# Another order of work in the mixture-of-experts stage between two attention runs (one core)

### Which function is being tuned?

```python
c = _layernorm(c + c, g2, b2)                      # B2: c = relu(attention @ Wo2 + bo2)
f = jax.nn.relu(c @ Wf + bf)
x = x + tanh(g_xattn[0]) * _layernorm(c + f, g3, b3)
h = _layernorm(x)                                  # layer 0 feed-forward
sh = _ln(jax.nn.silu(h @ sw1.T + sb1) * (h @ sw2.T + sb2), s_ln_g, s_ln_b)
shared_out = sh @ sw3.T + sb3
x_moe = h[index_b, index_t]                        # 512 rows
expert_scores = sigmoid(x_moe @ eg_w.T + eg_b)     # top1 of 8, weights by softmax with the shared score
z = _ln(jax.nn.silu(h1) * h2, sel_ln_g, sel_ln_b)  # h1, h2: x_moe through each expert
final_out = shared_out.at[index_b, index_t].set(shared_moe_out + expert_moe_out)
x = x + tanh(g_ffn[0]) * final_out
Q = _layernorm(x) @ Wq + bq                        # layer 1 attention: query
```

### What was edited?

Only the list changes; each piece does what it did. In the head the two halves of `SH_up` of chunk 0 stand on both sides of `B2_norm1`, `SH_t` of chunk 1 stands before `B2_h`, the halves of `SH_up` of chunk 1 before `B2_wf` and `B2_norm3`, and `SH_h` of chunk 1 before `SH_t` of chunk 3 (it was behind `SH_up` of chunk 3). `E_sw` stands before the second set of masks (it was behind them). In the query part each chunk's `Q3_x` stands before the `Q3_q` of the chunk ahead of it (it was behind it); VectorE's order there, by `Q3_norm` and `Q3_q`, stays as it was: norms 0 and 1, query 0, norm 2, query 1, norm 3, queries 2 and 3.

```diff
-MOE = (both("B2_o", 3) + both("SH_t", 0) + both("B2_wo", 3) + both("SH_up", 0) + both("B2_norm1", 3) + both("B2_h", 3)
-       + both("SH_t", 1) + [("SH_norm", 0)] + both("B2_wf", 3) + [("SH_h", 0)] + both("B2_norm2", 3) + [("SH_up", 1, 0)]
-       + both("B2_norm3", 3) + [("SH_up", 1, 1)] + both("SH_dn", 0) + both("SH_t", 2) + [("SH_norm", 1), ("G_h",)]
-       + both("SH_up", 2) + both("SH_t", 3) + [("SH_norm", 2)] + both("SH_up", 3) + [("SH_h", 1)] + both("SH_dn", 1)
-       + both("XG_t") + [("GATE",), ("G_b",)] + four("EU", 0) + [("SH_h", 2)] + four("EU", 1) + [("OH_t",)]
-       + both("SH_dn", 2) + [("SH_norm", 3), ("GATE2",), ("G_x",), ("E_bias", 0), ("E_bias", 1)] + four("EU", 2)
-       + [("SH_h", 3), ("E_mul", 0), ("E_mul", 1), ("E_bias", 2)] + [("OB", e) for e in range(NE // 2)] + both("SH_dn", 3)
-       + [("G_s",), ("EU", 3, 0), ("EU", 3, 1), ("E_norm", 0), ("E_mul", 2)] + [("OB", e) for e in range(NE // 2, NE)]
-       + [("EU", 3, 2), ("EU", 3, 3), ("E_bias", 3), ("E_h", 0)] + [("E_mul", 3)] + [("E_mask", 0, e) for e in range(NE)]
-       + [("ED", 0), ("ED", 1), ("E_norm", 1), ("E_h", 1)] + [("E_mask", 1, e) for e in range(NE)]
-       + [("E_sw",), ("E_out", 0), ("E_out", 1), ("ED", 2), ("ED", 3), ("E_out", 2), ("E_out", 3)]
-       + [("Q3_norm", 0)] + both("Q3_x", 0)
-       + [i for c in range(NC) for i in ([("Q3_norm", c + 1)] if c < NC - 1 else []) + both("Q3_q", c)
-          + (both("Q3_x", c + 1) if c < NC - 1 else [])])
+MOE = (both("B2_o", 3) + both("SH_t", 0) + both("B2_wo", 3) + [("SH_up", 0, 0)] + both("B2_norm1", 3) + [("SH_up", 0, 1)]
+       + both("SH_t", 1) + both("B2_h", 3) + [("SH_norm", 0), ("SH_up", 1, 0)] + both("B2_wf", 3) + [("SH_h", 0)]
+       + both("B2_norm2", 3) + [("SH_up", 1, 1)] + both("B2_norm3", 3) + both("SH_dn", 0) + both("SH_t", 2)
+       + [("SH_norm", 1), ("G_h",)] + both("SH_up", 2) + [("SH_h", 1)] + both("SH_t", 3) + [("SH_norm", 2)] + both("SH_up", 3)
+       + both("SH_dn", 1) + both("XG_t") + [("GATE",), ("G_b",)] + four("EU", 0) + [("SH_h", 2)] + four("EU", 1)
+       + [("OH_t",)] + both("SH_dn", 2) + [("SH_norm", 3), ("GATE2",), ("G_x",), ("E_bias", 0), ("E_bias", 1)]
+       + four("EU", 2) + [("SH_h", 3), ("E_mul", 0), ("E_mul", 1), ("E_bias", 2)] + [("OB", e) for e in range(NE // 2)]
+       + both("SH_dn", 3) + [("G_s",), ("EU", 3, 0), ("EU", 3, 1), ("E_norm", 0), ("E_mul", 2)]
+       + [("OB", e) for e in range(NE // 2, NE)] + [("EU", 3, 2), ("EU", 3, 3), ("E_bias", 3), ("E_h", 0), ("E_mul", 3)]
+       + [("E_mask", 0, e) for e in range(NE)] + [("E_norm", 1), ("E_sw",), ("ED", 0), ("ED", 1), ("E_h", 1)]
+       + [("E_mask", 1, e) for e in range(NE)] + [("E_out", 0), ("E_out", 1), ("ED", 2), ("ED", 3), ("E_out", 2), ("E_out", 3)]
+       + [("Q3_norm", 0)] + both("Q3_x", 0) + [("Q3_norm", 1)]
+       + [i for c in range(NC) for i in (both("Q3_x", c + 1) if c < NC - 1 else []) + both("Q3_q", c)
+          + ([("Q3_norm", c + 2)] if c < NC - 2 else [])])
```

### Where does the old version spend its time?

One profiled execution on the slowest core, in us unless ns is written; L12 is line 12 of the kernel. 1 busy time (PEld: TensorE's weight loads), 2 busy tenths in 40 slices (PEclk: granted clock), 3 DMA queues, 4 the chain that ended last, 5 costly groups with the idle time before them and its releaser, 6 DMA issues.

```text
span 2337.4 us, 33497 instructions
## 1 busy us (share of the span) xinstructions
PE 2160.2 (92%) x11786; PEld 826.8 (35%) x11786; DVE 1740.9 (74%) x3304; ACT 1214.6 (52%) x1357; POOL 297.2 (13%) x468
## 2 busy tenths in 40 slices
PE   4859999999989999999999889589999999999898
PEld 2532333333333333333333244323333333332465
DVE  6459888887677989898887557578888888883321
ACT  2323566655544666666664533116666666667111
POOL 2431114212231000000000003200000000000000
PEclk8977999999999999999999899869999999999899
DMA  7875041503014105023001304233005031000100
GB/s 210 193 260 74 2 58 18 71 5 46 22 33 81 22 2 74 1 27 48 2 34 41 64 19 129 81 68 53 2 1 74 2 57 19 1 2 1 41 18 18
DMA packets 96973, 115.34 MB, mean 49 GB/s; under 512 B 11872, under 2 KB 80371, under 8 KB 96435
## 3 DMA queue, kind: packets, MB, share of 16 engines
q1 hardware_dynamic: 95730, 110.37, 23.0%
q0 software_dynamic: 1088, 2.89, 0.5%
HBM read 70.43 MB, written 43.06 MB: 49 GB/s over the span
## 4 chain that ended last, share of the span: by engine, by line
PE 79%; DVE 12%; issue 3%; DMA 2%; ACT 2%; SPq 1%; POOL 1%; POOLq 0%; DVEq 0%; ACTq 0%
PE ps L1378 22%; PE ps L1356 20%; PE ps L1410 18%; DVE mxb L1806 7%; PE ps L1532 4%; PE ps L1289 3%; PE ps L1541 2%; PE ps L1296 1%; PE ps L1238 1%; PE ps L1388 1%; PE ps L1475 1%; PE ps L1246 1%; PE ps L1279 1%; DMA scr_v<-arena 1%; PE ps L1290 1%
## 5 line engine op out<-in xcount | busy, mean ns | idle before, releaser
L1806 DVE TENSOR_REDUCE mxb<-ps 128x1 f32<-128x512 f32 (+4 forms) x2304 | 1355.2, 646 | 141.2 <-PE ps L1356 117.5
L1072 ACT ACTIVATE arena<-ps 128x1024 f32<-128x1024 f32 (+4 forms) x1152 | 1076.7, 985 | 681.5 <-PE ps L1410 679.9
L1356 PE MATMUL ps<-arena 96*128 96x512 bf16 (+2 forms) x2688 | 778.2, 347 | 40.3 <-DVE mxb L1806 26.4
L1410 PE MATMUL ps<-arena 99*128 99x512 bf16 (+3 forms) x2304 | 647.5, 374 | 7.7 <-DMA arena<-scr_m 7.0
L1378 PE MATMUL ps<-arena 128*32 128x512 f32 (+4 forms) x4608 | 598.5, 592 | 3.0 <-POOL arena L919 1.7
L1356 PEld LDWEIGHTS ps<-arena 96*128 96x128 bf16 x2688 | 216.7, 98 | 641.7 <-issue 513.7
L1410 PEld LDWEIGHTS ps<-arena 99*128 99x128 bf16 (+1 forms) x2304 | 213.1, 99 | 246.5 <-ACT arena L1072 36.2
L857 POOL CAST mparts<-mneg 16x128 bf16<-16x128 f32 x48 | 13.5, 281 | 1195.0 <-DVE mneg L1820 1185.0
L1378 PEld LDWEIGHTS ps<-arena 128*32 128x32 f32 (+1 forms) x4608 | 91.1, 108 | 200.4 <-issue 171.6
L1532 PE MATMUL ps<-xT,arena 128*128 128x512 f32 x192 | 85.8, 608 | 1.2 <-ACT xT L1006 1.2
L819 POOL TENSOR_TENSOR rs<-ve,mhalf 128x4 f32<-128x4 f32 (+1 forms) x34 | 35.2, 1035 | 384.7 <-DVE ve L1715 235.4
(11 more groups left out here) (230 smaller groups left out, 1332.3 us busy)
## 6 DMA issues: line engine op xcount, KB each, us to landing
arena<-scr_k SPq DMA_DIRECT2D x72, 256.0 KB, 8.7
arena<-scr_q SPq DMA_DIRECT2D x60, 256.0 KB, 13.1
scr_v<-arena SPq DMA_DIRECT2D x12, 1024.0 KB, 5.7
arena<-scr_v SPq DMA_DIRECT2D x12, 1024.0 KB, 18.2
scr_k<-arena SPq DMA_DIRECT2D x36, 256.0 KB, 3.3
scr_q<-arena SPq DMA_DIRECT2D x36, 256.0 KB, 2.3
arena<-scr_q SPq DMA_DIRECT2D x48, 64.0 KB, 2.4
scr_m<-mparts SPq DMA_DIRECT2D x144, 4.0 KB, 1.4
```

Source lines behind the costliest of these rows:

```text
L1072: act.activation(probs[2 * (s % 2) + pair][0:kn, :, c0:CH], ps[0:kn, 2 * pair:2 * pair + 2, c0:CH], ACT.Exp, scale=scales[plan.units[u][0] ...
L1356: mm = pe.matmul(ps[:, b, at:at + n], sq[0:QROWS, j, q0:q0 + P], sk[0:QROWS, j, kb * CH:kb * CH + n], start=True, stop=not masked)
L1410: mm = pe.matmul(ps[0:kn, j, c0:CH], sk[0:QROWS + 3, j, kt * P:kt * P + kn], sq[0:QROWS + 3, j, qc * CH + c0:qc * CH + CH], start=True, st ...
L1806: dve.tensor_reduce(dst, ps[:, b, 0:nj * n].rearrange("p (j n) -> p j n", j=nj), AX.X, ALU.max).then_inc(ring_free, 1)
```

### What were the times without the change?

| | before |
|---|---|
| time, median of 3 (lowest to highest) | 2334.13 us (2333.03 to 2338.89) |
| profiled execution: its time, its span | 2339.38 us, 2337.4 us |
| TensorE (PE) busy | 2160.2 us, 92% |
| VectorE (DVE) busy | 1740.9 us, 74% |
| ScalarE (ACT) busy | 1214.6 us, 52% |
| GpSimd (POOL) busy | 297.2 us, 13% |
| PE busy, DVE busy in 1430 to 1460 us (of 30) | 30.00, 20.35 |
| PE busy, DVE busy in 1480 to 1530 us (of 50) | 24.25, 23.21 |
| granted TensorE clock in 1370:1380, 1380:1390, 1390:1400 | 1.00, 0.66, 1.00 |
| granted TensorE clock in 1490:1500, 1500:1510, 1510:1520, 1520:1530 | 0.50, 0.80, 0.88, 0.95 |

### What happened to the run time?

Run time stayed within half a per cent, up by 0.42%.

The change made the kernel slower: a median of 2346.54 us (2340.39 to 2359.74, 11 runs) beside 2338.54 us for the kernel before (2333.03 to 2343.16, 11 runs), a ratio of 1.0042 with a 95% interval of 1.0023 to 1.006: a loss of about 0.4%, small but clear of the noise. (The ratio is not the quotient of the two medians, which is 1.0034; its interval holds both.) The profiled executions differ by 8.1 us of span, 2345.5 against 2337.4 us, and nearly all of it lies inside the changed stage.

The account below looks back on a forecast made before the run. Nothing overlaps with attention in this stage, so its chain of waits moves the end: head -2, experts -3.7, query part +12, about +6.3 us. Predicted 2340.5 us, 8 times in 10 between 2333.5 and 2346.5 us.

Parts of the forecast that it names:

- Head: Start of the stage: B2's norm and next turn gain 4 to 5 us, chunk 1's turn waits some 3; 2 us gain.
- Query part: Start of norm 0 to end of projection 3: TensorE idles 7.4 us twice, rounds of about 14 us; 12 us more.
- End of the experts: Shared rows' weighing fits into VectorE's wait for the first expert product; last scatter ends about 3.7 us sooner.

### Why the prediction had the side and the main cause right, and the head and the starting time wrong

The main cause of the loss is the query part. The new order puts the turn (transposes) of chunk c+1 ahead of query projection c on TensorE, while VectorE still makes norm 2 after query 0 and norm 3 after query 1. So TensorE stood 7.45 us before turn 2 and 7.45 us before turn 3, each time for a norm, and 2.60 us before turn 1. Its waits between turn 0 and the last projection are 2.60 + 7.45 + 7.45 = 17.5 us; before they were 0.69 + 2.82 + 2.54 + 2.85 = 8.9 us. The stretch from the start of norm 0 to the second attention run grew from 39.14 to 47.91 us. With this part alone put back it took 39.31 us and the kernel 2337.91 us, a ratio of 1.0004 to the kernel before. With the norms made ahead of the projections, and the turns left ahead, it took 35.00 us. The two waits of the kernel before that stand between its first and last projection:

```profile
1508.88 3.70 PE L1296 MATMUL ps<-z,wq 128*128 128x512 f32 x8 [2.82 <-ACT z L1082]
...
1516.27 5.40 PE L1296 MATMUL ps<-xT,wq 128*128 128x512 f32 x8 [2.54 <-ACT xT L1082]
```

Point by point:

- *Starting time.* The forecast of 2340.5 us is 2334.13 us, the median of three times of the kernel before, plus 6.3 us. The changed kernel took 2346.54 us, 6.0 us more than forecast and 0.04 us above the range. Eleven times of the kernel before have a median of 2338.54 us, so 4.4 of the 6.0 us lie in the starting time and 1.7 us in the change (+8.0 us between the medians). 25 later times of the kernel before run from 2331.65 to 2345.01 us: the kernel's own spread is as wide as the range of 13 us that the prediction gave around the changed one.
- *Head, forecast -2 us: measured +1.5.* This is the step of the sum that failed. The prediction counted 4 to 5 us of gain at B2's norm, 3 us of new wait at the turn of the shared network's chunk 1 (moved ahead of chunk 3's turn), and nothing for what follows that wait. The wait for B2's norm fell from 5.41 to 1.63 us, and TensorE ended the up projection of chunk 2 4.0 us sooner (1404.19 against 1408.22). But the moved turn waited 3.89 us for VectorE's norm, so that over the whole head TensorE was idle only 0.6 us less (8.25 against 8.88). Behind the new wait its granted clock fell to 0.50, the lower of its two levels: groups of four matmuls of the next up projection took 2.07 us where they take 1.13, and over the whole head TensorE was busy 2.1 us longer with the same work (52.48 against 50.36). The prediction had a low clock after the waits of the query part and none here, where it had put a wait itself. With that turn put back the head took 55.53 us instead of 60.73.
- *First expert products, not in the forecast: measured +1.7.* All of it lies in the first up projection, which took 8.81 us where it took 7.11, at a low clock. It isn't shown to come from the moved turn: with the turn put back, and no wait there, it took 10.02 us. Its cause stays open.
- *Query part, forecast +12 us: measured +8.8.* The mechanism was right. The waits were called at 7.4 us twice, and the rounds called at 14 us came out at 13.64 and 13.65 us (projections started at 1502.56, 1516.20 and 1529.85). The sum was off twice. It set the two rounds of 14 us against 7.4 and 9.1 us, +11.5. But the four projections started 9.86, 7.39 and 9.12 us apart before, and the two rounds that grew are the first two: +10.0. The third shrank from 9.12 to 4.28 us, as projection 3 followed projection 2 at once. That gave back 4.8 us, where 3.8 + 11.5 - 12 leaves 3.3 us for it. TensorE's busy time hardly moved, 23.78 to 24.01 us: the order before had low stretches of its own (its projections 0 and 2 took 6.17 and 5.40 us), so the growth is waiting and not clock. In both kernels eight transposes here take 1.04 to 1.09 us where the granted clock is 1.00, and 1.97 us where it is 0.50; the projection of 4.44 us from 1502.56 lies where it rises (0.50, 0.88 and 1.00 in the three microseconds from 1503). The Trainium skill's TensorE: Matmul & The Clock Gate (Part 1) says that TensorE's clock gate has just two rates, and that durations in between come from other things than a rate in between. The rows agree on the two rates; the duration in between is here a group of eight matmuls in which the rate changes.
- *End of the experts, forecast -3.7 us: measured -3.6.* The weighing of the shared rows moved into a wait of VectorE (4.44 us before the change), and the stretch from the first expert down product to norm 0 fell from 26.67 to 23.10 us. The last scatter then waits only for VectorE's step behind the last product. The rows show it; no run put this step back alone.
- *The sum.* Forecast +6.3 us; the spans differ by 8.1 us (1.5 + 1.7 - 3.6 + 8.8, and about -0.3 outside the stage), the ratio is worth 9.8 us with an interval of 5.4 to 14 us (0.0042, 0.0023 and 0.006 of 2338.54). That the sum came near is in part luck: 3.5 us too little in the head and 1.7 us left out behind it stand against 3.2 us too much in the query part.

### What carries over to other kernels?

When several engines walk one list, moving a consumer forward helps only if the producer's place in *its own* engine's order moves too: here the turns went ahead of the projections, but the norms they need stayed behind the queries, and waits of 2.5 to 2.9 us behind the turns became waits of 7.45 us ahead of them. Moving the norms as well turned 47.91 us into 35.00. And when TensorE is made to wait early, look at the granted clock behind the wait and count slow matmuls as a cost with a spread: here TensorE was busy 2.1 us longer in the stretch with a new wait of 3.89 us in one execution, and 9.3 us longer in another. Last, take the starting time from as many executions as the forecast's range needs: three gave 2334.13 us, eleven 2338.54.

### What did the runs show that was not expected?

The same list does not take the same time in the same place. The head is identical in the changed kernel, in the one with the query part put back and in the one with each norm moved forward by one query; it took 60.73, 60.71 and 67.86 us. The instructions are the same, VectorE is busy 38.94, 38.78 and 38.93 us, but TensorE 52.48, 52.46 and 59.67 us, at granted clocks of 0.89, 0.89 and 0.78. In all three TensorE waits 3.9 us at the same turn and then drops to half speed; in two of them it is back after two groups of four matmuls, in the third it stays low through the up projection, the down projection and the next turn. That timeline, of the kernel with the norms moved forward:

```profile
1410.19 0.63 PE L1435 MATMUL ps<-identf,arena 128*128 128x128 f32 x4 [3.88 <-DVE arena L1724]
...
1420.07 2.08 PE L1289 MATMUL ps<-sw,z 128*128 128x256 f32 x4
...
1428.30 1.97 PE L1279 MATMUL ps<-identf,arena 128*128 128x128 f32 x8
```

So one wait of about 3.9 us was followed by a low clock of some 7 us or of 27 us (granted 0.50 from 1411 to 1438 in the last one). A shorter wait shows the same spread. TensorE waits 3.25 us before the first expert down projection in all five traces, and this took 7.14 us in three of them, 8.83 us with the norms moved forward and 10.00 us with the turn of chunk 1 put back. In the changed kernel:

```profile
1468.38 7.14 PE L1496 MATMUL ps<-arena 128*128 128x256 f32 x32 [3.25 <-DVE arena L1945]
```

And with the turn of chunk 1 put back, where the granted clock was 0.71 from 1463 to 1473:

```profile
1463.08 10.00 PE L1496 MATMUL ps<-arena 128*128 128x256 f32 x32 [3.25 <-DVE arena L1945]
```

The waits are equal, so the wait alone does not set what follows; what else does is left open. The Trainium skill's TensorE: Matmul & The Clock Gate (Part 1) says that the stretch at the low rate varies from run to run of one kernel. It speaks of a kernel's start; these traces, each of another order of the list, show such a spread in the middle of a kernel, behind equal waits. A profile of one execution is therefore good for the waits, which repeated to 0.01 us (3.89, 3.89 and 3.88; idle in the whole head 8.25, 8.25 and 8.19 us), and not for a difference of a few microseconds in the sum.
